# Linear attention layer: heads' normalizers with separate resources, a cast on another engine, and selections one channel block later

### What is the reference?

```python
def reference(x, ...):                       # x: (8, 8192, 1024)
    xn = layernorm(x)
    q, k, v = xn @ Wq + bq, xn @ Wk + bk, xn @ Wv + bv     # 16 heads of 64
    q_prime = exp(einsum('bnhd,df->bnhf', q, wq_feat))     # 256 features
    k_prime = exp(einsum('bnhd,df->bnhf', k, wk_feat))
    k_sum   = k_prime.sum(axis=1)
    D_inv   = 1.0 / (einsum('bnhf,bhf->bnh', q_prime, k_sum) + 1e-06)
    context = einsum('bnhf,bnhd->bhfd', k_prime, v)
    out     = einsum('bnhf,bhfd,bnh->bnhd', q_prime, context, D_inv)
    attn    = out.reshape(b, n, 1024) @ Wproj + bproj
    ffn     = einsum('bsd,od->bso', xn, W) + b + einsum('bsr,or->bso', xn @ V_r, C)
    return x + attn + ffn
```

### Which lines change?

The one resource each for Di, HI and LO becomes four, one for each quartet of heads; the cast that makes HI moves from ScalarE to VectorE; and the selections and multiplications of all 16 heads move from behind the FFN matmuls of channel block 3 to behind those of channel block 4.

```diff
-        rD16 = [R() for _ in range(4)]; rDi = R(); rHI = R(); rLO = R(); rHILO = [(R(), R()) for _ in range(4)]
+        rD16 = [R() for _ in range(4)]
+        rDi = [R() for _ in range(4)]; rHI = [R() for _ in range(4)]
+        rLO = [R() for _ in range(4)]; rHILO = [(R(), R()) for _ in range(4)]
...
         def heads_rows(q4):
             sl = slice(32 * q4, 32 * q4 + 4)
             plan.op("vector", lambda e, sl=sl: e.tensor_scalar_add(
-                Di16[sl, :], D16[sl, :], 1e-6), [rD16[q4]], [rDi])
+                Di16[sl, :], D16[sl, :], 1e-6), [rD16[q4]], [rDi[q4]])
             plan.op("scalar", lambda e, sl=sl: e.activation(
-                D16[sl, :], Di16[sl, :], AF.Ln), [rDi], [rD16[q4]])
+                D16[sl, :], Di16[sl, :], AF.Ln), [rDi[q4]], [rD16[q4]])
             plan.op("scalar", lambda e, sl=sl: e.activation(
-                Di16[sl, :], D16[sl, :], AF.Exp, scale=-1.0), [rD16[q4]], [rDi])
-            plan.op("scalar", lambda e, sl=sl: e.copy(HI16[sl, :], Di16[sl, :]),
-                    [rDi], [rHI])
+                Di16[sl, :], D16[sl, :], AF.Exp, scale=-1.0), [rD16[q4]], [rDi[q4]])
+            plan.op("vector", lambda e, sl=sl: e.tensor_copy(
+                HI16[sl, :], Di16[sl, :]), [rDi[q4]], [rHI[q4]])
             plan.op("vector", lambda e, sl=sl: e.tensor_sub(
-                LO16[sl, :], Di16[sl, :], HI16[sl, :]), [rDi, rHI], [rLO])
+                LO16[sl, :], Di16[sl, :], HI16[sl, :]), [rDi[q4], rHI[q4]], [rLO[q4]])
             a = 4 * q4
-            dma("gpsimd", HILO[a:a + 4, :], HI16[sl, :], [rHI], [rHILO[q4][0]])
-            dma("gpsimd", HILO[16 + a:16 + a + 4, :], LO16[sl, :], [rLO], [rHILO[q4][1]])
+            dma("gpsimd", HILO[a:a + 4, :], HI16[sl, :], [rHI[q4]], [rHILO[q4][0]])
+            dma("gpsimd", HILO[16 + a:16 + a + 4, :], LO16[sl, :], [rLO[q4]], [rHILO[q4][1]])
...
                 ffn_part(oc, obank[oc], orbank[oc])
-                if oc == 3:
+                if oc == 4:
                     for h in range(NH):
                         heads_sel_mult(h)
```

### Where does the old version spend its time?

The page is one execution under the profiler, slowest core; times in us unless marked ns, Lnnn a source line. Parts: engine busy times, 40 slices in busy tenths (PEclk is TensorE's granted clock), DMA queues, the critical chain, the costliest instruction groups (busy, mean ns, idle before and its releaser), DMA issues.

```text
span 2886.3 us, 32151 instructions; the slowest of 8 cores (2862.4 to 2886.3 us)
## 1 busy us (share of the span) xinstructions
PE 2250.6 (78%) x9058; PEld 793.7 (27%) x9058; DVE 1244.9 (43%) x1990; ACT 784.7 (27%) x1377; POOL 210.2 (7%) x407
## 2 busy tenths in 40 slices
PE   1788888887777777798777977797779777977786
PEld 0223333322222222232222322232223222322222
DVE  3554454455555555533343334333433343334333
ACT  1133332233333233333033213321332133113312
POOL 2000000000000000020110011101010101010100
PEclk9788888787888878887888988898899789888987
DMA  5201111111111111052201220122022202220211
GB/s 102 67 24 39 39 44 45 44 44 44 45 44 44 44 44 32 29 91 70 81 29 54 81 81 27 57 81 81 20 63 81 81 16 67 81 74 20 71 52 37
DMA packets 96024, 156.66 MB, mean 54 GB/s; under 512 B 18000, under 2 KB 35152, under 8 KB 95856
## 3 DMA queue, kind: packets, MB, share of 16 engines
q1 hardware_dynamic: 73872, 117.56, 12.6%
q0 software_dynamic: 21984, 37.07, 6.1%
HBM read 105.60 MB, written 50.33 MB: 54 GB/s over the span
## 4 chain that ended last, share of the span: by engine, by line
PE 66%; DVE 16%; issue 7%; ACT 6%; DMA 4%; DVEq 1%; POOL 0%; ACTq 0%; POOLq 0%; SPq 0%
PE px L474 6%; PE pb L403 5%; PE pb L419 4%; PE pa L419 4%; PE px L440 4%; PE pa L403 3%; DVE xn_sb L390 3%; PE pd L498 3%; DVE tmpA L388 3%; PE pc L498 3%; PE prb L603 3%; DVE yT L609 3%; PE pmrb L565 2%; PE px L551 2%; PE px L665 2%
## 5 line engine op out<-in xcount | busy, mean ns | idle before, releaser
L504 ACT ACTIVATE kp<-pc 128x512 bf16<-128x512 f32 x256 | 152.5, 596 | 773.7 <-PE pc L498 767.4
L556 ACT ACTIVATE qp<-pc 128x512 bf16<-128x512 f32 x128 | 78.4, 613 | 986.6 <-PE px L551 945.6
L603 PE MATMUL prb<-HILO,cst_sb 32*64 32x512 bf16 x128 | 76.9, 601 | 251.1 <-DMA HILO<-LO 186.1
L403 PE MATMUL pa<-xn_sb,W 128*128 128x512 bf16 x512 | 170.2, 441 | 128.6 <-DVE xn_sb L390 128.6
L474 PE MATMUL px<-kp,vaug 128*65 128x256 bf16 x1024 | 223.5, 306 | 20.8 <-DVE ctxacc L480 20.8
L480 DVE TENSOR_TENSOR ctxacc<-ctxacc,px 65x256 f32<-65x256 f32 x256 | 106.4, 416 | 198.7 <-PE px L474 192.1
L504 ACT ACTIVATE kp<-pd 128x512 bf16<-128x512 f32 x256 | 152.5, 596 | 75.3 <-PE pd L498 63.9
L440 PE MATMUL px<-xn_sb,W 128*128 128x512 bf16 x512 | 161.4, 393 | 9.0 <-DVE kt_sb L448 9.0
L403 PE MATMUL pb<-xn_sb,W 128*128 128x512 bf16 x512 | 146.6, 438 | 0.0
L556 ACT ACTIVATE qp<-px 128x512 bf16<-128x512 f32 x256 | 140.1, 606 | 22.3 <-PE px L551 22.1
L498 PE MATMUL pd<-cstb_sb,kt_sb 64*128 64x256 bf16 x512 | 108.9, 296 | 35.7 <-ACT kp L504 35.7
(11 more groups left out here) (138 smaller groups left out, 3252.7 us busy)
## 6 DMA issues: line engine op xcount, KB each, us to landing
xb<-xT SPq DMA_DIRECT2D x256, 256.0 KB, 5.6
outT<-osb SPq DMA_DIRECT2D x128, 256.0 KB, 2.5
xn_scratch<-xn_sb SPq DMA_DIRECT2D x128, 128.0 KB, 1.7
xn_sb<-xn_scratch POOLq DMA_DIRECT2D x128, 128.0 KB, 4.1
yT<-yodd POOLq DMA_DIRECT2D x32, 256.0 KB, 2.9
W<-wk POOLq DMA_DIRECT2D x8, 256.0 KB, 5.9
W<-wv POOLq DMA_DIRECT2D x8, 256.0 KB, 6.6
W<-wq POOLq DMA_DIRECT2D x8, 256.0 KB, 17.7
```

The source lines that it names most:

```text
L403: plan.op("tensor", lambda e, ph=ph, dc=dc, oc=oc: e.matmul(ph[:], proj_w[:, dc, 128 * oc:128 * (oc + 1)], xn_sb[:, dc, :], start=(dc == 0 ...
L504: plan.op("scalar", lambda e, kpx=kpx, kfp=kfp: e.activation(kpx[:], kfp[:], AF.Exp), [rkfp], [rkpx])
L556: plan.op("scalar", lambda e, qpx=qpx, qfp=qfp: e.activation(qpx[:], qfp[:], AF.Exp), [rqfp], [rqpx])
L603: plan.op("tensor", lambda e, dbp=dbp, h=h: e.matmul(dbp[0:64, :], e32_sb[:, 64 * h:64 * (h + 1)], HILO[:], start=True, stop=True), [rC32] ...
```

### How fast was the old version?

| | |
|---|---|
| time, median of 3 runs | 2888.39 us (2888.37 to 2889.35) |
| profiled execution: its own time, span of its slowest core | 2887.85 us, 2886.3 us |
| spans of the 8 cores | 2862.4 to 2886.3 us |
| busy: TensorE (PE), VectorE (DVE), ScalarE (ACT), GpSimd (POOL) | 2250.6, 1244.9, 784.7, 210.2 us |
| PE prb L603 waited for DMA HILO<-LO | 186.1 us in 14 waits |
| yT<-yodd transfers, issue to landing (median) | 2.9 us |

### What was expected?

TensorE was taken to set the second half's pace, except when idle awaiting normalizers. Move 2.15 plus cast 0.8 gave 2.95 us a block, 16 blocks, 47 us: 2888 - 47 = 2841; predicted 2843 us, range 2826 to 2862.

### What happened to the run time?

Faster: a run takes 1.8% less time than it did.

The kernel after the change took 2834.89 us, against 2888.03 us for the kernel before: ratio 0.9824, 95% interval 0.9812 to 0.9835, so 47.7 to 54.3 us less. Executions in which one die ran at a lower granted clock are left out of this and all later ratios.

A forecast was written before the change was run, and what follows sets the result against it.

The forecast's parts named there:

- the price of the block at the full clock: Channel-block-4 matmuls moved ahead of the selections: pd's inherit the slow stretch, 3.88 us instead of 2.15; net gain 2.15 us a block.
- The cast is on the serial chain: HI cast ahead of HILO: 616 ns on ScalarE against 407 ns on VectorE, four times, gains 0.8 us a block.
- almost nothing: Separate resources for Di, HI and LO: no sizeable gain, as VectorE keeps its program order.
- The way to the other side: Projection stalls on second yodd transfer, clock stays low: costs 2 x 1.73 us a block, about 2896 us; slower given 0.03.

### Why was the prediction right?

The forecast was 2843 us, 45 us less, from a sum of 2.95 us for each of 16 blocks (47 us, of which 2 us were held back without a reason); 51 us less were measured (ratio 0.9824, interval 0.9812 to 0.9835), and the traces give 3.17 us a block.

**The main cause is that a block of nine matmuls moved into time in which TensorE had stood idle.** In each block of 512 tokens TensorE waits for the reciprocals of the denominators: 13.3 us before the change, 10.2 us after. The FFN matmuls of channel block 4 need neither them nor anything made from them, and used to stand behind the wait. With the selections moved one channel block later, and nothing else, the kernel took 0.9877 of the time before (0.9853 to 0.9900), 35 us less.

**The move paid the price of the block at the full clock, as forecast.** The moved matmuls had taken 3.7 to 4.1 us behind the selections, 4.00 us on average, at a granted clock of or near 0.50 (1.2 GHz); the same nine take 2.15 us at 1.00 (2.4 GHz), from their start to the next matmul. A reader of the rows who books the whole 4 us as gain forgets that the clock is still low when the next matmuls come. After the change the FFN matmuls of block 5 took 3.93 us, and some of the first projection matmuls were slow too. The cost of the slow stretch, in excess of the time at 1.00, is nearly the same on both sides: (4.00 - 2.15) + (2.29 - 2.15) = 1.99 us a block before, in the two FFN blocks; (3.93 - 2.15) + (3.70 - 3.46) = 2.02 us after, in block 5 and in the first two projections. That they agree to 0.03 us is in part chance: the same excess is 1.90 us with the move alone and 2.21 us with the cast alone. What was gained is 2.12 us a block, the forecast 2.15 us. The matmuls of 512 columns start 0.43 us apart in the slow stretch and 0.216 us apart behind it. The Trainium skill, "TensorE: Matmul & The Clock Gate", section "Wait — 56ns, not 53.3ns?", gives 426.7 and 215.7 ns for the two levels; this trace agrees.

**The cast is on the serial chain, as forecast.** Add, Ln, Exp, cast and subtract run four times in a row before the selections can begin. The cast was 616 ns on ScalarE and is 418 ns on VectorE; with the cast alone moved, a quartet of heads went from 3.45 to 3.27 us, the selections began 0.73 us sooner (0.8 us were forecast), and the kernel took 0.9971 of the time before (0.9956 to 0.9987). That is 8 us in place of 13 us: in that run's trace the matmuls behind the selections stayed slow for 0.22 us longer, which took part of it back. The subtract behind it, with two tensors in, one fp32 and one bf16, takes 683 ns on the same 4x512 elements. The Trainium skill, "VectorE: DVE Perf Modes", section "The perf-mode tier table", puts a copy from fp32 SBUF in a mode twice as fast as an operation on two fp32 tensors, and has no row for mixed ones; the trace agrees in kind, 418 against 683 ns, less than twice.

**The four resources were worth a little more than the "almost nothing" of the forecast, and this is the term that was mis-sized.** The reason given held: VectorE keeps its program order, so no quartet overtakes another. But with a shared Di the add of the next quartet also waited for the end of the subtract. Without that wait it starts 0.71 us after the subtract's start in place of 0.79 us; with only this part of the change the quartets ran 3.38 to 3.41 us apart and the selections began 0.27 us sooner. Cast and resources together bring the start of the selections forward by 1.01 us a block, against 0.8 us forecast. In time the resources alone brought nothing: two executions, at 2884 and 2887 us, beside 2880 us for the kernel before. There the 16 selections and multiplies took 12.43 us a block in place of 11.91 us, as the planner, without the add's wait, put a wait on VectorE's own semaphore ahead of every multiply, 0.07 us for each pair of heads; after the full change the subtract waits for the cast on its own engine, and the multiplies need no such wait (11.87 us). By the traces the three parts alone thus give 2.33 us (move), 0.55 us (cast) and -0.21 us (resources), in sum 2.67 us a block, and together 3.17 us: the 0.5 us between them matches the 0.52 us of the longer selections. That wait is read from the traces; no run changes it alone.

**The way to the other side did not open, but it was near.** The prediction's worst case was that the projection would now have to wait for the second transfer of the odd heads' products. After the change that transfer is issued at 1776.12, lands 2.8 us later, and is needed some 1.5 us after that. Only where the clock came back early was it close: in two of the 16 blocks the fifth matmul of the projection comes about 0.1 us late, its weight load 2.93 and 2.96 us after the transfer's issue, 0.1 us after its landing; in sum that is nothing. With the selections one channel block later again, TensorE waited 2.55 us for it in each of the 16 blocks, the clock stayed low until well into the second projection, and the kernel was slower than after the change: 0.9917 of the time before (0.9893 to 0.9941) in place of 0.9824. The stretch behind the selections thus needs one block of FFN matmuls to cover that transfer, and the change leaves exactly one, which covers it only at the low clock. By an estimate from these starts, with all matmuls at the full clock the fifth of the projection would be due 3.0 us after the first on pd (2.15 us and four times 0.216 us), while the transfer, issued 1.4 us after that first one, lands 4.2 us after it: a wait of 1.2 us.

### What carries over to other kernels?

Work that does not depend on a long wait belongs in front of it, but book it at what it costs at the full clock: if the clock falls in the wait, whatever stands behind the wait inherits the slow stretch. Before moving a second piece, look for what the first still covered; here one block of matmuls at the low clock hides a 2.8 us transfer, and taking it away cost 1.6 us a block where a simple count promised a gain of 2.15 us. Giving buffers separate names frees nothing on an engine whose own program order already sets the sequence, beyond the short wait between neighbours; and a wait that it drops in one place can come back in another, as it did ahead of the multiplies here, so look at the waits of the whole list.

### What did the runs show of the hardware that had not been expected?

The slow stretch behind the selections has no fixed length. In one block of the kernel after the change it went on for 5.6 us from the first matmul behind the selections (1774.69 to about 1780.3). In another block of the same trace the matmuls on pd start at 1681.98, and the windows of that block (length, then busy time and count of TensorE's matmuls and weight loads, VectorE, ScalarE and GpSimd, then granted clock, DMA share, GB/s) have the clock at 1.00 three microseconds later, with the same work in front:

```profile
1682.00:1685.00 3.00, 2.94 (x8) 0.98 (x8) 0.84 (x2) 0.00 (x0) 0.52 (x1) 0.57 0.19 42
...
1685.00:1690.00 5.00, 4.91 (x22) 2.09 (x23) 1.50 (x2) 0.00 (x0) 0.00 (x0) 1.00 0.26 79
```

That is where the projection came near to having to wait for the transfer of the odd heads' products (`yT<-yodd`), in the timeline of the weight loads: four at full speed, a hold of 0.42 us, and the fifth 2.96 us after the transfer's issue.

```profile
1683.41 0.52 POOL L290 DMA_DIRECT2D yT<-yodd  x1 [5.60 <-PE pd L656]
...
1685.40 0.55 PEld L667 LDWEIGHTS pa<-yT,W 128*128 128x128 bf16 x4 [0.23 <-issue]
...
1686.37 0.56 PEld L667 LDWEIGHTS pa<-yT,W 128*128 128x128 bf16 x4 [0.42 <-issue]
```

And through the whole selection stretch, 11.9 us in which TensorE counts as busy for 9.35 us, the granted clock stayed at 0.50. TensorE did 16 selection matmuls there, on 32 of the 128 rows and 64 of the 128 columns, with a gap in each pair; the clock rose only during the full-size matmuls without gaps that follow. Whether the shape or the gaps kept it low, no run here separates.

A wait of VectorE on its own semaphore took 0.07 us each time: the add behind a subtract starts 0.79 us after the subtract's start with it and 0.71 us without.
